# Low halves of the last two units on VectorE, a later last output projection, and the last value moves issued by ScalarE

## The chip, the cores and the metric

The kernel runs on one core of one Trainium2 chip. The metric is the device time of one execution in microseconds (us), the median of several runs. In the profile PE is the matrix engine (TensorE), PEld its weight load, DVE is VectorE, ACT is ScalarE, POOL is GpSimd, and SP is SyncE, which issues all DMA transfers of the kernel before. "SPq" is SP's queue of DMA issues.

## The reference

The inputs are x and ctx of 64 x 128 x 256 (batch, channels, time), all in float32. The block is a gated cross attention followed by a gated spiking feed-forward layer:

```python
q = Wq @ layernorm(x) + bq;  k = Wk @ ctx + bk;  v = Wv @ ctx + bv     # 8 heads of 16 channels
q, k = rope(q), rope(k)                                                # on half of each head
p = softmax(q k^T / 4);  a = Wo @ (p v) + bo
x = x + tanh(g_xattn) * a
h = relu(layernorm(x) @ W_fc^T) ** 2                                   # 1024 hidden features
y = h @ W_proj^T
x = x + tanh(g_ffn) * (spikes counted over 5 steps driven by y) / 5
```

## The kernel before

The batch is cut into 32 units (`UNITS`) of two batch rows. Each unit passes through a software pipeline seven iterations deep, and each iteration has 64 slots. The table `SCHEDULE` gives every step a slot on its engine, `place` turns it into a position in the whole run (an iteration offset `ahead` and the slot), and each engine walks through all slots and emits what is `due`. So the tables fix the order of instructions on each engine by hand; semaphores alone tie the engines together. `FIRST` and `LAST` can shift a step for the first or last four units (`EDGE`); both are empty before. A unit is called here by its number, u0 to u31.

The steps of a unit that matter for the end of the run, in the order of the data:

- **Attention end.** `v_products` (L859) fills a bank that ACT copies to `usb` in two halves (`copy_u`, L547). SP then issues four small DMAs that gather the softmax sums (`move_sums`, L334), and four that bring the values to `oc` (`move_v`, L341). DVE takes the reciprocal of the sums (L661), SP writes them to a scratch buffer in DRAM (`put_sums`, L348), and spreads them back over partitions into `rec` with four DMAs (`spread_sums`, L354). POOL multiplies, `on = oc * rec` (`gated`, L428).
- **Output projection.** PE multiplies `on` by the gated Wo (`project_out`, step `wo`, L795); DVE adds bias and residual into x2 (step `x2`, L700) and takes its statistics.
- **Turn.** PE transposes x2 (`turn`, L804), ACT writes the high half `xh` (L515), DVE the low half `xl` (L717).
- **Feed-forward.** The four `first_product` chunks (step `fc`, L879) give hidden features. For each chunk f ACT does relu (L447), square (L454) and the rounded high part `hid_hi` (`high_half`, L460), and POOL the remainder, `hid_lo = hid - hid_hi` (`low_half`, L401). PE then does two `second_product` halves for each chunk (step `proj`, L895, six matmuls for each half, eight halves for each unit).
- **Spikes.** ACT copies y (L509), DVE counts (L621, four of L626) and forms the output `fo` (L633), SP stores it (L358).

The squares of chunk f and the relus reuse two buffers, so `square` of chunk f waits until the low half of chunk f-2 is done. The first products and the output projection share the banks `ga` and `gb`.

The order of PE around the change, in iteration slots counted from the start of iteration 32 (unit in brackets):

```
fc0 (u30) 52, fc1 53, fc2 56, fc3 60, proj0 (u30) 61, wo (u31) 67, proj1 (u30) 68, proj2 69,
proj3 75, proj4 84, proj5 85, proj6 95, turn (u31) 104, proj7 (u30) 104, fc0 (u31) 116
```

On DVE: xl (u30) 19, reciprocal (u31) 23, counts of u29 at 26, 27, 31, 44, 46 and `fo` at 60, then x2 (u31) 67. On POOL: low halves 0 and 1 (u30) 39, `gated` (u31) 60, low halves 2 and 3 (u30) 71 and 77. On ACT: the second half of `usb` (u31) 9, xh (u30) 17, y (u29) 28, relu of chunk 0 (u30) 41.

Of the kernel before, what the change touches and what calls it, by code (L numbers as in the profile page):

```python
# [5 lines left out]
F32 = mybir.dt.float32  # L6
# [102 lines left out]
FIRST = {  # L109
}  # L110
LAST = {
}


# [20 lines left out]
def build(nc, x, ctx_in, gx, gf, wq, wk, wv, wo, bq, bk, bv, bo, wfc, wproj, cos, sin, eye, out,  # L135
# [7 lines left out]
    with ctx:  # L143
# [9 lines left out]
        def sem(name):  # L153
# [84 lines left out]
            sem(n) for n in ("sums_in", "rsums_done", "rsums_out", "rec_in"))  # L238
        on_done, wo_mm, x2_done = (sem(n) for n in ("on_done", "wo_mm", "x2_done"))
        xt_mm, xh_done, xl_done = sem("xt_mm"), sem("xh_done"), sem("xl_done")  # L240
        fc_mm, relu_done, hid_done, hi_done, lo_done, proj_mm, y_out = (
            sem(n) for n in ("fc_mm", "relu_done", "hid_done", "hi_done", "lo_done", "proj_mm", "y_out"))
        count_step, fo_done = sem("count_step"), sem("fo_done")
        stored = [sem("stored0"), sem("stored1")]

        def iterations(eng, body, once=lambda i: None):
            for i in range(-LEAD, UNITS + LAG):
                body(i)
                once(i)

        def vector_splits(u):

# [33 lines left out]
        @block.sync  # L286
        def _(sp):
            def once(i):

                if i == -LEAD:  # L290
                    for n, src in enumerate((wq, wk)):
                        sp.dma_start(wqk_sb[:, n, :], src).then_inc(s_wqk, 16)
                    for dst, src in ((bq_sb, bq), (bk_sb, bk), (bv_sb, bv), (bo_sb, bo)):
                        sp.dma_start(dst[:, :], src.rearrange("(c a) -> c a", a=1)).then_inc(s_small, 16)
                    for n, g in enumerate((gx, gf)):
                        sp.dma_start(gates[:, n:n + 1],
                                     g.rearrange("(a n) -> a n", a=1).to_broadcast([128, 1])
                                     ).then_inc(s_small, 16)
                    for dst, src in ((cos_sb, cos), (sin_sb, sin), (wv_sb, wv), (wo_sb, wo), (eye_sb, eye)):
                        sp.dma_start(dst[:, :], src).then_inc(s_w, 16)  # L300
                    sp.dma_start(wfc_sb, wfc.rearrange("(n p) f -> p n f", p=128)).then_inc(s_ffn, 16)
                    sp.dma_start(wproj_sb, wproj.rearrange("(n p) f -> p n f", p=128)).then_inc(s_ffn, 16)
                    sp.wait_ge(s_const, 1)
                    for p in range(2):
                        sp.dma_start(stack[p][KROWS:KROWS + 3, :, :, 1, :],
                                     ones[KROWS:KROWS + 3, :].unsqueeze(1).to_broadcast([3, NB * H, T])
                                     ).then_inc(s_ones, 16)

            def stack_parts(u, b):

                wait(sp, p3_done, u.count(1, 1))

                wait(sp, score_mm, u.count(ITEMS, (b + 1) * H - 2 * ITEMS))
                cols = slice(b * T, (b + 1) * T)
                for n, (qp, kp) in enumerate(zip(Q_PARTS, K_PARTS)):
                    sp.dma_start(stack[u.par][n:KROWS:6, b, :, :, :],
                                 parts[:, qp:kp + 4:3 + kp - qp, cols]).then_inc(stacked[u.par][b], 16)

            def body(i):
                for s in range(SLOTS):  # L320
                    if u := due(i, s, 3, "load_x"):
                        wait(sp, xn_done, u.count(1, -1))
                        sp.dma_start(xa[u.par][:, :, :], x_u[u.k]).then_inc(x_in[u.par], 16)
                    if u := due(i, s, 3, "load_ctx"):
                        wait(sp, v_mm, u.count(1, -1))
                        sp.dma_start(ca[u.par][:, :, :], c_u[u.k]).then_inc(c_in[u.par], 16)
                    if u := due(i, s, 0, "load_residual"):
                        wait(sp, x2_done, u.count(1, -1))
                        sp.dma_start(xr[u.par][:, :, :], x_u[u.k]).then_inc(xr_in[u.par], 16)
                    if u := due(i, s, -1, "move_sums"):  # L330

                        wait(sp, u_out, u.count(2, 2))
                        for j in range(4):
                            sp.dma_start(sums[32 * j:32 * j + 32, :],  # L334
                                         usb[32 * j + D:32 * j + D + 1, :, :, :].rearrange("p g b t -> p (g b t)")
                                         ).then_inc(sums_in, 16)
                    if u := due(i, s, -1, "move_v"):
                        wait(sp, u_out, u.count(2, 2))
                        wait(sp, on_done, u.count(1, 0))
                        for j in range(4):  # L340
                            sp.dma_start(oc[32 * j:32 * j + 32, :],  # L341
                                         usb[32 * j:32 * j + D, :, :, :].rearrange("p g b t -> p (g b t)")
                                         ).then_inc(oc_in, 16)
                    if u := due(i, s, -1, "put_sums"):

                        wait(sp, rsums_done, u.count(1, 1))
                        wait(sp, rec_in, u.count(64, 0))
                        sp.dma_start(scratch.rearrange("j g n -> (j g n)").rearrange("(p n) -> p n", p=128),  # L348
                                     rsums[:, :]).then_inc(rsums_out, 16)
                    if u := due(i, s, -1, "spread_sums"):  # L350
                        wait(sp, rsums_out, u.count(16, 16))
                        wait(sp, on_done, u.count(1, 0))
                        for j in range(4):
                            sp.dma_start(rec[32 * j:32 * j + 32, :],  # L354
                                         scratch[j].unsqueeze(0).to_broadcast([D, 2, W])).then_inc(rec_in, 16)
                    if u := due(i, s, -3, "store"):
                        wait(sp, fo_done, u.count(1, 1))
                        sp.dma_start(out_u[u.k], fo[u.par][:, :, :]).then_inc(stored[u.par], 16)  # L358
                    for b in range(NB):
                        if u := due(i, s, 2, "stack", b):  # L360
                            stack_parts(u, b)
                    if u := due(i, s, 1, "stack_max"):
                        wait(sp, m3_done, u.count(1, 1))
                        for n in range(3):
                            sp.dma_start(stack[u.par][KROWS + n:KROWS + n + 1, :, :, 0, :],
                                         mparts[:, n, :]).then_inc(m_stacked[u.par], 16)

            iterations(sp, body, once)
            for p in range(2):
                sp.wait_ge(stored[p], 16 * UNITS // 2)  # L370
# [3 lines left out]
        def _(pool):  # L374
# [20 lines left out]
                nc.gpsimd.tensor_tensor(rs[:, :], ve[:, :], minus_half[:, :], ALU.pow  # L395
                                        ).then_inc(rs_done, 1)

            def low_half(u, f):
                wait(pool, hi_done, u.count(FCH, f + 1))
                wait(pool, proj_mm, u.count(FCH, f + 1 - FCH))  # L400
                nc.gpsimd.tensor_tensor(hid_lo[:, f, :, :], hid[f % 2],  # L401
                                        hid_hi[:, f, :, :].bitcast(F32), ALU.subtract).then_inc(lo_done, 1)

            def body(i):
                for s in range(SLOTS):
                    if (u := due(i, s, 2, "scaled")) and not vector_splits(u):
# [12 lines left out]
                    if u := due(i, s, 3, "rs1"):  # L419
                        inverse_deviation(u, mv1, ve1, rs1, mv1_done, ve1_done, rs1_done, xn_done)  # L420
                    for f in range(FCH):
                        if u := due(i, s, -2, "low", f):
                            low_half(u, f)
                    if u := due(i, s, -1, "gated"):
                        wait(pool, oc_in, u.count(64, 64))
                        wait(pool, rec_in, u.count(64, 64))
# [8 lines left out]
        def _(act):  # L435
# [14 lines left out]

            def square(u, f):
                wait(act, relu_done, u.count(FCH, f + 1))
                wait(act, lo_done, u.count(FCH, f - 1))
                nc.scalar.activation(hid[f % 2], relu[f % 2], ACT.Square  # L454
                                     ).then_inc(hid_done, 1)

# [84 lines left out]
            def copy_u(u, b):  # L541

                wait(act, pv_mm, u.count(GROUPS, 2 * b + 2))
                if b == 0:
                    wait(act, sums_in, u.count(64, 0))
                    wait(act, oc_in, u.count(64, 0))
                nc.scalar.activation(usb[:, :, b, :], u_bank[:, :].rearrange("p (g t) -> p g t", g=2),  # L547
                                     ACT.Copy).then_inc(u_out, 1)

            iterations(act, body, once)  # L550

# [2 lines left out]
        def _(dve):  # L554
# [101 lines left out]
            def body(i):  # L656
                for s in range(SLOTS):
# [57 lines left out]
                    if u := due(i, s, -2, "xl"):  # L715
                        wait(dve, xh_done, u.count(1, 1))
                        nc.vector.tensor_tensor(  # L717
                            xl[u.par][:, :, :], ga[:, :].rearrange("p (n c) -> p n c", n=2),
                            xh[u.par][:, :, :].bitcast(F32), ALU.subtract).then_inc(xl_done, 1)
                    for n in range(STEPS + 1):  # L720
                        if u := due(i, s, -3, "count", n):
                            count_spikes(u, n)
# [16 lines left out]
        def _(pe):  # L739
# [144 lines left out]

            def second_product(u, f, half):
                if half == 0:
                    wait(pe, lo_done, u.count(FCH, f + 1))
                    if f == 0:
                        wait(pe, y_out, u.count(1, 0))
                        if u.k == 0:  # L890
# [77 lines left out]
```

## Time and profile before

| what | value |
|---|---|
| median of 3 runs | 993.16 us (989.56 to 993.30) |
| the profiled execution's own time | 992.65 us |
| its span, first to last instruction | 990.8 us |
| mean granted clock of PE | 0.981 |
| busy: PE, DVE, ACT, POOL | 905.7, 809.6, 709.2, 634.2 us |
| PE waits of over 1 us after the first 100 us | two: 1.09 us near 111 us and 3.37 us before `wo` of u31 |

Times in the rows are from the start of the span. A row of the chain gives start, duration, what ran. A row of an engine's timeline gives start, duration (of the whole group, where "x4" says that four were merged), engine, line, operation and tiles, and in brackets how long the engine had sat idle and what ended that.

### The profile page before, as it was taken

What the parts mean: (1) busy time and instruction counts of PE and PEld (TensorE: products, weight loads), DVE (VectorE), ACT (ScalarE), POOL (GpSimd) and SP (SyncE); (2) the same over time, 40 slices, a digit from 0 to 9 for tenths busy, and PEclk for the clock granted to TensorE, in tenths of its full rate; (3) what the DMA queues carried; (4) which work ended last, traced back from release to release, by engine and by line L of the source; (5) the groups of instructions that cost most, each with busy time, mean ns of one, the idle gap of its engine ahead of it and who ended that gap; (6) DMA issues with size and microseconds to landing.
All of it is one profiled execution on the core that took longest, in us unless ns stands there. A gap on an engine that the chain in (4) does not pass through costs nothing.

```text
span 990.8 us, 21972 instructions
## 1 busy us (share of the span) xinstructions
PE 905.7 (91%) x7882; PEld 700.2 (71%) x7882; DVE 809.6 (82%) x1490; ACT 709.2 (72%) x1283; POOL 634.2 (64%) x390
## 2 busy tenths in 40 slices
PE   1758999999999999999999999999999999999986
PEld 1334677777777777777777777777777777788766
DVE  4699788888988888889888888898888889887533
ACT  2246777787778777878787777787777878787753
POOL 1535676776777767667767776677676767762342
PEclk9778999999999999999999999999999999999999
DMA  5424444443444444434444443444444444434110
GB/s 151 113 66 120 118 123 120 112 109 106 111 130 119 106 122 113 105 103 119 131 108 112 123 114 97 109 123 118 111 123 112 104 106 115 131 84 104 53 38 22
DMA packets 168642, 106.57 MB, mean 108 GB/s; under 512 B 25590, under 2 KB 160086, under 8 KB 168534
## 3 DMA queue, kind: packets, MB, share of 16 engines
q1 hardware_dynamic: 168534, 105.17, 40.8%
q8 instruction: 63, 1.03, 0.4%
q14 instruction: 45, 0.37, 0.1%
HBM read 36.11 MB, written 8.91 MB: 45 GB/s over the span
## 4 chain that ended last, share of the span: by engine, by line
DVE 31%; POOL 20%; PE 18%; issue 15%; ACT 9%; SPq 3%; DMA 1%; ACTq 0%; POOLq 0%; DVEq 0%
DVE cnt L626 12%; DVE mx L667 11%; POOL scaled L261 9%; POOL qk L270 6%; PE u_bank L859 4%; POOL hid_lo L401 4%; PE max L826 3%; PE score L842 3%; PE y_bank L895 3%; ACT qk L482 2%; DVE st L599 2%; ACT xn_hi L473 2%; ACT xh L515 2%; ACT probs L533 2%; ACT hid_hi L460 1%
## 5 line engine op out<-in xcount | busy, mean ns | idle before, releaser
L667 DVE TENSOR_REDUCE mx<-max 128x2 f32<-128x512 f32 x512 | 331.9, 683 | 38.0 <-PE max L826 35.8
L533 ACT ACTIVATE probs<-score 128x512 f32<-128x512 f32 x512 | 290.0, 595 | 99.7 <-PE score L842 92.7
L401 POOL TENSOR_TENSOR hid_lo<-hidden,hid_hi 128x512 fp32r<-128x512 f32 x128 | 201.1, 1571 | 168.9 <-ACT hid_hi L460 165.7
L826 PE MATMUL max<-stack 96*128 96x256 bf16 x1024 | 198.5, 282 | 32.6 <-DVE mx L667 29.2
L842 PE MATMUL score<-stack 99*128 99x256 bf16 x1024 | 176.9, 275 | 1.5 <-DMA stack<-mparts 1.5
L895 PE MATMUL y_bank<-wproj_hi,hid_hi 128*128 128x256 f32 x512 | 169.2, 331 | 0.0
L261 POOL TENSOR_TENSOR scaled<-qk,cos_sb 64x1024 f32<-64x1024 f32 x31 | 105.0, 3386 | 70.9 <-ACT qk L478 70.9
L826 PEld LDWEIGHTS max<-stack 96*128 96x128 bf16 x1024 | 74.1, 99 | 100.7 <-DVE mx L667 61.9
L626 DVE SCALAR_TENSOR_TENSOR cnt<-y_sb,cnt 128x512 f32<-128x512 f32 x128 | 143.3, 1120 | 0.5
L895 PE MATMUL y_bank<-wproj_hi,hid_lo 128*128 128x256 f32 x512 | 143.7, 281 | 0.0
L895 PE MATMUL y_bank<-wproj_lo,hid_hi 128*128 128x256 f32 x512 | 143.3, 280 | 0.0
L680 DVE TENSOR_TENSOR turned<-qk,sin_sb 32x1024 f32<-32x1024 f32 x64 | 92.7, 1449 | 58.3 <-ACT qk L478 57.2
L859 PE MATMUL u_bank<-probs,vp 128*32 128x256 f32 x2048 | 139.1, 390 | 0.0
L842 PEld LDWEIGHTS score<-stack 99*128 99x128 bf16 x1024 | 94.8, 98 | 25.6 <-issue 8.9
L895 PEld LDWEIGHTS y_bank<-wproj_hi,hid_hi 128*128 128x128 f32 x512 | 97.1, 190 | 11.4 <-issue 8.7
L895 PEld LDWEIGHTS y_bank<-wproj_hi,hid_lo 128*128 128x128 f32 x512 | 97.6, 191 | 8.7 <-issue 7.4
L895 PEld LDWEIGHTS y_bank<-wproj_lo,hid_hi 128*128 128x128 f32 x512 | 97.0, 189 | 0.0
L275 POOL TENSOR_TENSOR qk<-qk,parts 128x1024 f32<-128x1024 f32 x31 | 66.5, 2144 | 36.2 <-ACT parts L492 36.2
L859 PEld LDWEIGHTS u_bank<-probs,vp 128*32 128x32 f32 x2048 | 54.0, 110 | 47.9 <-issue 22.1
L454 ACT ACTIVATE hidden<-hidden 128x512 f32<-128x512 f32 x128 | 80.3, 627 | 1.0
L270 POOL TENSOR_TENSOR qk<-scaled,turned 64x1024 f32<-64x1024 f32 x31 | 73.1, 2359 | 12.2 <-DVE turned L680 12.2
L460 ACT ACTIVATE hid_hi<-hidden 128x512 fp32r<-128x512 f32 x128 | 80.2, 627 | 0.1
(97 smaller groups left out, 1832.5 us busy)
## 6 DMA issues: line engine op xcount, KB each, us to landing
stack<-parts SPq DMA_DIRECT2D x384, 128.0 KB, 2.5
xa<-in_x SPq DMA_DIRECT2D x32, 256.0 KB, 3.0
ca<-in_ctx SPq DMA_DIRECT2D x32, 256.0 KB, 3.0
xr<-in_x SPq DMA_DIRECT2D x32, 256.0 KB, 2.9
oc<-usb SPq DMA_DIRECT2D x128, 64.0 KB, 2.5
rec<-scratch SPq DMA_DIRECT2D x128, 64.0 KB, 2.2
out<-fo SPq DMA_DIRECT2D x32, 256.0 KB, 2.3
sums<-usb SPq DMA_DIRECT2D x128, 4.0 KB, 2.1
```

What stands on the lines that cost most here:

```text
L261: arith.tensor_tensor(scaled[:, :, :].rearrange("p n (b t) -> p (n b) t", b=NB), qk[u.par][0:H * ROT, :, :].rearrange("p n (b t) -> p (n b ...
L270: arith.tensor_tensor(qk[u.par][0:H * ROT, :, :], scaled[:, :, :], turned[:, :, :], ALU.add).then_inc(rope_done, 1)
L401: nc.gpsimd.tensor_tensor(hid_lo[:, f, :, :], hid[f % 2], hid_hi[:, f, :, :].bitcast(F32), ALU.subtract).then_inc(lo_done, 1)
L460: nc.scalar.activation(hid_hi[:, f, :, :], hid[f % 2], ACT.Copy).then_inc(hi_done, 1)
L533: nc.scalar.activation(probs[:, n % 8, :, :], score_bank[n % 2][:, :].rearrange("p (n t) -> p n t", n=2), ACT.Exp, scale=1.0 / D ** 0.5).t ...
L626: nc.vector.scalar_tensor_tensor(out=cnt[n % 2][:, :], in0=y, scalar=thresholds[n], in1=cnt[(n - 1) % 2][:, :], op0=ALU.is_gt, op1=ALU.add ...
L667: nc.vector.tensor_reduce(mx[u.par][:, :, n // H, n % H], max_bank[n % 2][:, :].rearrange("p (n t) -> p n t", n=2), AX.X, ALU.max, negate= ...
L680: nc.vector.tensor_tensor(turned[dst:dst + half, :, :].rearrange("p n (b t) -> p (n b) t", b=NB), qk[u.par][src:src + half, :, :].rearrang ...
L826: last = nc.tensor.matmul(max_bank[n % 2][:, half * T:(half + 1) * T], q[0:KROWS, half * 128:half * 128 + 128], k[0:KROWS, :], start=True, ...
L842: last = nc.tensor.matmul(score_bank[n % 2][:, half * T:(half + 1) * T], k[0:KROWS + 3, half * 128:half * 128 + 128], q[0:KROWS + 3, :], s ...
L859: last = nc.tensor.matmul(u_bank[32 * j:32 * j + 32, top * T:(top + 1) * T], vp[u.par][:, 2 * b + half, 4 * top + j, :], probs[:, (4 * g + ...
L895: last = nc.tensor.matmul(y_bank[:, b * T:(b + 1) * T], hh[:, f, half, b * C:(b + 1) * C], w[:, 2 * f + half, :], start=(f == 0 and half = ...
```

## The change

Three things change, for the last units only. `LAST` moves the low halves of u30 eleven slots ahead and the output projection of u31 nineteen slots back, so that it stands behind `proj5` of u30 instead of behind `proj0`. The low halves of u30 and u31 are done by DVE and no longer by POOL, with a semaphore of their own (`lo_last`), on which `square` and `second_product` then wait. And the four DMAs that bring the values of u31 to `oc` are issued by ACT right behind its second copy to `usb`, no longer by SP.

```diff
 LAST = {
+    "low": (0, 0, -11, 0), "wo": (0, 0, 0, 19),
 }
+        def move_values(eng, u):
+            wait(eng, u_out, u.count(2, 2))
+            wait(eng, on_done, u.count(1, 0))
+            for j in range(4):
+                eng.dma_start(oc[32 * j:32 * j + 32, :],
+                              usb[32 * j:32 * j + D, :, :, :].rearrange("p g b t -> p (g b t)")
+                              ).then_inc(oc_in, 16)
+
+        def vector_halves(u):
+            return u.k >= UNITS - 2
+
+        def low_half(eng, arith, u, f, done):
+            wait(eng, hi_done, u.count(FCH, f + 1))
+            wait(eng, proj_mm, u.count(FCH, f + 1 - FCH))
+            arith.tensor_tensor(hid_lo[:, f, :, :], hid[f % 2], hid_hi[:, f, :, :].bitcast(F32),
+                                ALU.subtract).then_inc(done, 1)
+
+        def wait_low(eng, n):
+            own = FCH * (UNITS - 2)
+            if n > own:
+                wait(eng, lo_last, n - own)
+            else:
+                wait(eng, lo_done, n)
...
-                    if u := due(i, s, -1, "move_v"):
-                        wait(sp, u_out, u.count(2, 2))
-                        wait(sp, on_done, u.count(1, 0))
-                        for j in range(4):
-                            sp.dma_start(oc[32 * j:32 * j + 32, :],
-                                         usb[32 * j:32 * j + D, :, :, :].rearrange("p g b t -> p (g b t)")
-                                         ).then_inc(oc_in, 16)
+                    if (u := due(i, s, -1, "move_v")) and u.k < UNITS - 1:
+                        move_values(sp, u)
...
-                        if u := due(i, s, -2, "low", f):
-                            low_half(u, f)
+                        if (u := due(i, s, -2, "low", f)) and not vector_halves(u):
+                            low_half(pool, nc.gpsimd, u, f, lo_done)
...
             def square(u, f):
                 wait(act, relu_done, u.count(FCH, f + 1))
-                wait(act, lo_done, u.count(FCH, f - 1))
+                wait_low(act, u.count(FCH, f - 1))
...
                 nc.scalar.activation(usb[:, :, b, :], u_bank[:, :].rearrange("p (g t) -> p g t", g=2),
                                      ACT.Copy).then_inc(u_out, 1)
+                if u.k == UNITS - 1 and b == 1:
+                    move_values(act, u)
...
+                    for f in range(FCH):
+                        if (u := due(i, s, -2, "low", f)) and vector_halves(u):
+                            low_half(dve, nc.vector, u, f, lo_last)
...
             def second_product(u, f, half):
                 if half == 0:
-                    wait(pe, lo_done, u.count(FCH, f + 1))
+                    wait_low(pe, u.count(FCH, f + 1))
```

The new order on DVE for u30 is: counts 0 and 1 of u29, low halves 0 and 1 of u30, counts 2, 3 and 4 of u29, low half 2, `fo` of u29, low half 3, x2 of u31. For u31 it is: counts 0, 1, 2 of u30, low halves 0 and 1 of u31, counts 3 and 4 and `fo` of u30, low halves 2 and 3.

## Rows read from the trace of the kernel before

**Rows 1.** The page, part 1: busy time, share and instructions of each engine.

```profile
PE 905.7 (91%) x7882; PEld 700.2 (71%) x7882; DVE 809.6 (82%) x1490; ACT 709.2 (72%) x1283; POOL 634.2 (64%) x390
```

**Rows 2.** The chain that ended last, 948 us to the end: start, us, what.

```profile
948.51 0.61 ACT usb L547
...
951.66 0.59 SPq L341
...
957.11 0.55 SPq L354
...
963.75 5.76 PE y_bank L895 x36
...
977.31 5.94 PE y_bank L895 x48
```

**Rows 3.** Timeline of PE, 952 to 981 us.

```profile
952.60 0.39 PE L879 MATMUL gb<-xh,wfc_hi 128*128 128x256 f32 x1 [0.71 <-DVE xl L717]
...
962.63 1.13 PE L795 MATMUL ga<-on,wo_gated 128*128 128x512 f32 x2 [3.37 <-POOL on L428]
...
969.35 0.60 PE L804 MATMUL ga<-eye_sb,x 128*128 128x128 f32 x4
...
971.36 0.39 PE L879 MATMUL gb<-xh,wfc_hi 128*128 128x256 f32 x1 [0.71 <-DVE xl L717]
...
980.16 0.38 PE L895 MATMUL y_bank<-wproj_hi,hid_hi 128*128 128x256 f32 x1
```

**Rows 4.** Timeline of ACT, 951 to 958 us.

```profile
951.23 0.60 ACT L515 ACTIVATE xh<-ga 128x512 fp32r<-128x512 f32 x1 [2.12 <-PE ga L804]
...
957.76 0.63 ACT L460 ACTIVATE hid_hi<-hidden 128x512 fp32r<-128x512 f32 x1
```

**Rows 5.** Timeline of DVE, 951 to 965 us.

```profile
951.86 0.69 DVE L717 TENSOR_TENSOR xl<-ga,xh 128x512 fp32r<-128x512 f32 x1 [5.90 <-ACT xh L515]
...
953.38 2.87 DVE L626 SCALAR_TENSOR_TENSOR cnt<-y_sb,cnt 128x512 f32<-128x512 f32 x4
956.29 0.75 DVE L633 SCALAR_TENSOR_TENSOR fo<-cnt,gates,x 128x512 f32<-128x512 f32 x1
963.79 0.75 DVE L700 SCALAR_TENSOR_TENSOR x<-ga,bias_o,xr 128x512 f32<-128x512 f32 x1 [6.75 <-PE ga L795]
```

**Rows 6.** Timeline of POOL, 958 to 981 us.

```profile
958.47 1.29 POOL L401 TENSOR_TENSOR hid_lo<-hidden,hid_hi 128x512 fp32r<-128x512 f32 x1 [0.23 <-ACT hid_hi L460]
961.31 1.26 POOL L428 TENSOR_TENSOR on<-oc,rec 128x512 f32<-128x512 f32 x1 [1.56 <-issue]
...
978.82 2.54 POOL L401 TENSOR_TENSOR hid_lo<-hidden,hid_hi 128x512 fp32r<-128x512 f32 x2 [0.30 <-ACT hid_hi L460]
```

**Rows 7.** Timeline of SP's queue, 949 to 956 us.

```profile
949.14 2.42 SPq L334 DMA_DIRECT2D sums<-usb  x4
951.66 3.53 SPq L341 DMA_DIRECT2D oc<-usb  x4
955.29 0.53 SPq L348 DMA_DIRECT2D scratch<-rsums  x1
```

**Rows 8.** Windows: length, then PE, PEld, DVE, ACT, POOL busy, PE clock, DMA.

```profile
110.00:115.00 5.00, 3.92 (x38) 2.26 (x39) 4.33 (x10) 3.72 (x7) 3.38 (x2) 1.00 0.63 178
...
964.00:965.00 1.00, 1.00 (x7) 1.00 (x7) 0.96 (x3) 0.00 (x0) 1.00 (x1) 0.51 0.00 0
```

**Rows 9.** Timeline of PE near 111 us: its second longest wait after 100 us.

```profile
111.08 0.39 PE L826 MATMUL max<-stack 96*128 96x256 bf16 x2 [1.09 <-DVE mx L667]
```

**Rows 10.** Timeline of DVE and POOL near 914 us.

```profile
914.13 1.28 POOL L401 TENSOR_TENSOR hid_lo<-hidden,hid_hi 128x512 fp32r<-128x512 f32 x1 [14.04 <-ACT hid_hi L460]
...
914.38 1.58 DVE L626 SCALAR_TENSOR_TENSOR cnt<-y_sb,cnt 128x512 f32<-128x512 f32 x1
```

**Rows 11.** Single lines, whole run: ns min/median/max, first and last start us.

```profile
L626 DVE SCALAR_TENSOR_TENSOR cnt<-y_sb,cnt x128: 679/692/2160, 144.4 to 986.8; 128x512 f32<-128x512 f32 x128
...
L732 DVE TENSOR_TENSOR xn_lo<-xn,xn_hi x32: 671/673/692, 8.1 to 868.8; 128x512 fp32r<-128x512 f32 x32
...
L341 SPq DMA_DIRECT2D oc<-usb x128: 582/595/1797, 90.6 to 953.6; - x128
```

More of the change, by code:

```diff
@@ L240, in build @@
         xt_mm, xh_done, xl_done = sem("xt_mm"), sem("xh_done"), sem("xl_done")
-        fc_mm, relu_done, hid_done, hi_done, lo_done, proj_mm, y_out = (
-            sem(n) for n in ("fc_mm", "relu_done", "hid_done", "hi_done", "lo_done", "proj_mm", "y_out"))
+        fc_mm, relu_done, hid_done, hi_done, lo_done, lo_last, proj_mm, y_out = (
+            sem(n) for n in ("fc_mm", "relu_done", "hid_done", "hi_done", "lo_done", "lo_last", "proj_mm",
+                             "y_out"))
         count_step, fo_done = sem("count_step"), sem("fo_done")
@@ L396, in inverse_deviation @@
                                         ).then_inc(rs_done, 1)
[L398 to L402, printed above, removed]
             def body(i):
```

## The prediction

> **What bounds the kernel now.** I read the page's busy times first. They show PE in use for 91% of the span and every other engine with slack [rows 1], so PE sets the pace of the middle. The change touches only u30 and u31, whose affected work lies behind 948 us. So the question is what sets the last 42 us, and that is read from the chain of waits for that stretch, and then from each engine's timeline, to see who stood in whose way.
>
> The chain [rows 2] runs from ACT's last copy to usb, through SP's issues of sums, values, scratch and spread, to POOL's gated product. PE sits idle for 3.37 us and starts wo of u31 at 962.63 [rows 3]. Then come 36 matmuls of u30 (proj1 to proj6) in 5.76 us, and only then the turn of u31 at 969.35. DVE had x2 ready long before: 963.79 plus 0.75 is 964.54 [rows 5]. So the turn stood 4.8 us behind second products that nobody needed yet. After the turn comes the tail that nothing shortens: fc of u31 from 971.36, 48 second products to 983.25, the counts and the store.
>
> **Moving wo behind proj5.** With wo at time W, x2 follows at W + 1.16 and ends at W + 1.91 [rows 3, 5]. One half product (proj6, 6 matmuls, 5.94 / 48 x 6 = 0.74 us, [rows 2]) lies between, hidden by the x2 chain. The turn starts at W + 1.95, and from turn to fc it is 2.01 us as before (971.36 - 969.35, [rows 3]). So fc of u31 starts at W + 3.96, where it was W + 8.73. The gain of this step is 4.77 us, if W were the same. Of it 36 x 0.124 = 4.45 us is matmul time at full clock, and 5.76 - 4.45 = 1.3 us is the low clock into which PE fell after the 3.37 us of idleness (granted 0.51, the lower level of 1.2 GHz, [rows 8]).
>
> **Where W goes.** In the new order wo waits for proj0 to proj5 of u30, so for low halves 0, 1, 2 on DVE. Call F the start of fc0 of u30, before 952.60 [rows 3].
>
> - The high half of chunk 1 ends at 957.76 + 0.63 = 958.39, so F + 5.79 [rows 4]. The low half on DVE has no row of its own; the nearest is xn_lo, the same subtraction on the same shape and types: 0.67 us, 32 times within 0.02 [rows 11]. I take 0.69 with the start gap. Low half 1 ends at F + 6.52.
> - Then counts 2, 3 and 4 of u29 stand ahead of low half 2: 3 x 0.73 = 2.19 us (four took 2.87, [rows 5]). They were done in an idle stretch before; this is the new queueing. Low half 2 ends at F + 6.52 + 2.19 + 0.72 = F + 9.43, and proj4 starts at F + 9.47. Without any wait it would have started at F + 5.8 + 4 x 0.74 = F + 8.8.
> - proj4 and proj5 take 1.42 (12 matmuls at 0.118), so W = F + 10.9.
>
> **The four issues by ACT.** ACT's second usb copy ends at 949.12 [rows 2], and its next instruction is xh of u30, which started at 951.23 when the turn was done [rows 4]. No ACT issue is in this trace. The nearest rows are SP's: median 0.595, longest 1.80 [rows 11]; four sums took 2.42 [rows 7]. With these ACT is free at about 951.60, and xh, xl and F of u30 come 0.37 later: F = 952.97. The bounds are 0 (issues under 0.5 us each) and 2.7 us, if ACT's four and SP's four took turns at 0.6 each (949.15 + 8 x 0.6 = 953.95). I take 0.37, since SP's own issues run back to back at one steady price. Queued behind ACT's issues are xh of u30, y of u29, and through xh all of u30's feed-forward.
>
> What this buys: SP no longer spends 951.66 to 955.19 on oc [rows 7]. The reciprocal (behind xl) ends at about 953.3, scratch is issued then instead of at 955.29, two us sooner. gated started 4.2 us after the first spread issue (961.31 - 957.11, [rows 2, 6]), so it moves to about 959.3 and ends at 960.6. W waits for F + 10.9 = 963.9 anyway, so these two us come to nothing.
>
> **A collision.** gated on POOL at 959.3 to 960.6 now falls on DVE's low half 1 and counts 2 and 3 (from 958.8). Near 914 us a count beside a POOL low half took 1.58 us [rows 10] against 0.68 alone [rows 11]: 0.90 more. Before, gated ran while DVE was idle. I put in 0.90; the bounds are 0 and one whole gated product, 1.26 [rows 6]. Then proj4 starts at 952.97 + 9.47 + 0.90 = 963.34 and W = 964.77 instead of 962.63: 2.14 later.
>
> The rows near 914 agree with a rule of the Trainium skill, page "SBUF — State Buffer", section "Who interferes with whom": a DVE instruction with two SBUF inputs and a GpSimd instruction that reads SBUF hold one shared port in turn, each for its whole length. By that rule the price could be the whole 1.26 us instead of 0.90, and the sum below would be -1.6 instead of -1.9.
>
> **The last unit.** Relative to fc0 of u31, low half 1 ends at + 6.52, counts 3 and 4 and fo of u30 take 0.73 + 0.73 + 0.78 (fo is 0.75, [rows 5]), low half 2 ends at + 9.48, and proj4 starts at + 9.49. Before it started at 980.16 - 971.36 = + 8.80 [rows 3], POOL's low half 2 having started at 978.82 [rows 6]. So DVE, though twice as fast at the subtraction, gives it 0.69 us later, as fo stands ahead of it. Behind proj4 nothing else is late: low half 3 ends 0.7 after low half 2, two half products take 1.4. The bounds are 0 and one more contended count, 0.9.
>
> **The sum.** + 2.14 (wo later) - 4.77 (turn right behind it) + 0.69 (low half 2 of u31) = -1.94 us. Against the profiled execution's own time of 992.65 that is 990.7. The median shown is 993.16, half a us higher, from which it is 991.2. I take 991.0.
>
> **The rivals.**
>
> - *No collision* (chance 0.17): gated slips between DVE's instructions. Then -2.8 us, about 990.1. For it: the 0.90 is from one pattern and POOL may start where DVE is waiting for the high half. Against it: from 959.5 on DVE is busy without a gap.
> - *The clock stays low* (0.13): PE now waits about 1.8 us for low half 2 (961.6 to 963.3). A wait of 1.09 us at 111 left the granted clock at 1.00 [rows 8, 9], that of 3.37 us halved it. If 1.8 also does, wo and the turn run slow, up to 1.3 us as before: -0.6 us, about 992.3.
> - *A wait takes the place of the one removed* (0.10): the gain of 4.77 is used up by W, as low half 2 stands behind more on DVE than I count, the mechanism being DVE's order. It needs 1.9 us more in front of it, which two more contended counts (1.8) would nearly give: change about 0, 993.
> - *ACT's issues become the bound, and it is slower* (0.10): ACT must issue while SP does. With turns at 0.6 each, xh of u30 comes 2.7 us late, that is 2.3 beyond my 0.37, and the sum is +0.4, about 993.3. It decides from 1.15 us for each ACT issue on (xh at 953.5). If each took the longest of SP's, 1.80, ACT is free at 956.4, and the kernel is 2.9 us slower, 995.8. For it: one oc issue in the very stretch took 1.63, and with ACT and SP together more are in flight. Against it: SP's sums were steady at 0.59.
>
> The Trainium skill, page "DMA: Bandwidth & Descriptors", section "Queues, rings and completion order", says that SP and ACT have no descriptor generator of their own. If that means turns, it is the +0.4 of the last rival. No row here shows ACT issuing.
>
> **How the numbers follow.** My forecast has 0.45, the rivals 0.50, and 0.05 is left for what I have not seen. A time differs measurably from no change beyond about 0.5%, 5 us here; all cases but the extreme of the last rival lie within it. The cases give -2.8 to +0.4 around 993.16 or 992.65. The three runs themselves spread over 3.7 us, more than the effect, so the range has to take that in: 988.3 to 993.6. Faster by over 0.5% would need 5 us, more than the 4.77 us of the whole step, so only the runs' spread gives it: 0.06. Slower by as much would need each ACT issue to pass 2 us: 0.02. Within: 0.92.
>
> **What would show each step.** In the profile after: four ACT issues from 949.15 to about 951.6, and xh of u30 right behind; scratch issued near 953.3 and gated near 959.3; one of counts 2 to 4 of u29 at about 1.6 us; proj4 of u30 near 963.3; wo near 964.8, with no wait for gated; the turn 1.95 us behind it; fc of u31 near 968.7; the last second product ending near 981.3 instead of 983.25; the span near 988.9. I am wrong if xh of u30 starts after 952.5, if the granted clock falls between 962 and 972, or if fc of u31 starts more than 4.3 us after wo.

## The result, and the profile after

The changed kernel takes 991.19 us (median of 22 runs, 988.27 to 992.47) against 993.10 us for the kernel before (22 runs, 989.56 to 995.36). The ratio is 0.998, with a 95% interval from 0.9971 to 0.9989: 1.9 us less, in an interval of about 1.1 to 2.9 us. The forecast was 991.0 us and -1.94 us. Its range, 988.3 to 993.6 us, also holds "no change", so the median alone hardly tests the mechanism; the comparison of single steps below does.

The two profiled executions alone would not have shown it: their spans are 990.8 and 990.6 us. The windows of the first 100 us show a likely part of the reason. Both programs do the same there, but PE was granted different clocks. Here is the kernel before, and then the changed one (length, busy times of PE, PEld, DVE, ACT, POOL, the PE clock, DMA):

```profile
0.00:50.00 50.00, 21.97 (x60) 10.56 (x61) 29.25 (x50) 12.08 (x17) 18.05 (x23) 0.86 0.47 131
50.00:100.00 50.00, 35.11 (x248) 18.17 (x249) 46.59 (x71) 26.00 (x44) 24.29 (x15) 0.83 0.36 95
```

```profile
0.00:50.00 50.00, 21.38 (x62) 10.31 (x62) 29.78 (x51) 12.08 (x17) 18.04 (x23) 0.73 0.50 131
50.00:100.00 50.00, 37.27 (x236) 20.11 (x240) 46.12 (x70) 26.09 (x44) 23.64 (x15) 0.74 0.36 92
```

ACT's last copy to usb, which no version here touches, began at 948.51 us before and at 950.17 after; over the profiles of this study it lies between 944.94 and 950.47. The early clock does not explain all of that: two kernels whose first 100 us had the same clocks, 1.00 and 0.90 (the first two experiments below), began this copy at 947.35 and 944.94. So a span mixes a few us from ahead of the change with the effect. I therefore measure **the tail**: from the start of that copy to the end of the last fo. It was 988.26 - 948.51 = 39.75 us before, and is 987.33 + 0.75 - 950.17 = 37.91 us after: **-1.84 us**. A second profile of the changed kernel gave 37.92. Times "after the copy" below count from the start of that copy.

Timeline of PE in the changed kernel (L899 is the first product, L915 the second, L815 wo, L824 the turn), to be set beside [rows 3]:

```profile
955.01 0.38 PE L899 MATMUL gb<-xh,wfc_hi 128*128 128x256 f32 x1 [1.46 <-DVE xl L734]
...
965.19 0.38 PE L915 MATMUL y_bank<-wproj_hi,hid_hi 128*128 128x256 f32 x1 [1.44 <-DVE hid_lo L267]
...
966.70 1.02 PE L815 MATMUL ga<-on,wo_gated 128*128 128x512 f32 x2
...
968.66 0.63 PE L824 MATMUL ga<-eye_sb,x 128*128 128x128 f32 x4 [0.24 <-DVE x L717]
...
970.70 0.38 PE L899 MATMUL gb<-xh,wfc_hi 128*128 128x256 f32 x1 [0.71 <-DVE xl L734]
...
979.98 0.39 PE L915 MATMUL y_bank<-wproj_hi,hid_hi 128*128 128x256 f32 x1 [0.53 <-DVE hid_lo L267]
```

PE's wait of 3.37 us for POOL is gone. In its place stand two waits for DVE's low half 2, 1.44 us in u30 and 0.53 us in u31, and fc of u30 waits 1.46 instead of 0.71. The turn follows wo by 1.96 us. The granted clock stayed at its upper level, 1.00 or 2.4 GHz, in every window of 1 us from 948 to 985 (two longer windows of the same trace, to be set beside [rows 8]):

```profile
964.00:966.00 2.00, 0.81 (x6) 0.81 (x7) 2.00 (x4) 0.00 (x0) 0.00 (x0) 1.00 0.00 0
966.00:968.00 2.00, 2.00 (x14) 1.52 (x13) 0.64 (x2) 0.00 (x0) 0.00 (x0) 1.00 0.37 131
```

Timeline of ACT, [rows 4] before. The four issues take 2.73 us, and xh stands right behind them:

```profile
950.17 0.60 ACT L562 ACTIVATE usb<-u_bank 128x512 f32<-128x512 f32 x1 [1.55 <-PE u_bank L879]
950.80 2.73 ACTq L257 DMA_DIRECT2D oc<-usb  x4
953.64 0.60 ACT L530 ACTIVATE xh<-ga 128x512 fp32r<-128x512 f32 x1 [2.87 <-PE ga L824]
```

Timeline of DVE, [rows 5] before, and of POOL, [rows 6] before. The three counts ahead of low half 2 take 3.10 us, and POOL's gated product lies inside them:

```profile
961.43 3.10 DVE L643 SCALAR_TENSOR_TENSOR cnt<-y_sb,cnt 128x512 f32<-128x512 f32 x3
964.46 0.68 DVE L267 TENSOR_TENSOR hid_lo<-hidden,hid_hi 128x512 fp32r<-128x512 f32 x1
```

```profile
962.52 1.47 POOL L443 TENSOR_TENSOR on<-oc,rec 128x512 f32<-128x512 f32 x1 [13.02 <-issue]
```

SP's queue, [rows 7] before. Scratch is issued 5.1 us after the copy instead of 6.8, but the spread, which waits for it to land, follows only 3.06 us later, where it was 1.82:

```profile
955.27 0.34 SPq L369 DMA_DIRECT2D scratch<-rsums  x1
958.33 2.45 SPq L375 DMA_DIRECT2D rec<-scratch  x4
```

### The profile page after: what moved, and what is told of

Same layout as the page of the kernel before. It is cut to its first block, busy times and chain, and to the rows that moved or that the text cites. A ratio compares the mean times of both kernels' runs of the same rounds, so it can differ in the third digit from the quotient of the medians.

```text
span 990.6 us, 21972 instructions
## 1 busy us (share of the span) xinstructions
PE 906.7 (92%) x7882; PEld 700.3 (71%) x7882; DVE 817.5 (83%) x1498; ACT 708.7 (72%) x1283; POOL 622.9 (63%) x382
## 4 chain that ended last, share of the span: by engine, by line
DVE 33%; POOL 20%; PE 18%; issue 15%; ACT 10%; ACTq 0%; DMA 0%; POOLq 0%; SPq 0%; DVEq 0%
DVE cnt L643 13%; DVE mx L684 12%; POOL scaled L287 9%; POOL qk L296 6%; POOL hid_lo L267 5%; PE u_bank L879 5%; PE max L846 3%; PE score L862 3%; ACT qk L497 2%; DVE st L616 2%; PE y_bank L915 2%; ACT xn_hi L488 2%; ACT probs L548 2%; ACT xh L530 2%; ACT hid_hi L475 2%
## 5 line engine op out<-in xcount | busy, mean ns | idle before, releaser
L267 POOL TENSOR_TENSOR hid_lo<-hidden,hid_hi 128x512 fp32r<-128x512 f32 x120 | 189.7, 1581 | 151.6 <-ACT hid_hi L475 146.1
L915 PE MATMUL y_bank<-wproj_hi,hid_hi 128*128 128x256 f32 x512 | 168.4, 329 | 2.0 <-DVE hid_lo L267 2.0
L643 DVE SCALAR_TENSOR_TENSOR cnt<-y_sb,cnt 128x512 f32<-128x512 f32 x128 | 146.5, 1144 | 0.5
L915 PE MATMUL y_bank<-wproj_hi,hid_lo 128*128 128x256 f32 x512 | 143.0, 279 | 0.0
L915 PE MATMUL y_bank<-wproj_lo,hid_hi 128*128 128x256 f32 x512 | 142.6, 279 | 0.0
L915 PEld LDWEIGHTS y_bank<-wproj_hi,hid_hi 128*128 128x128 f32 x512 | 96.4, 188 | 13.7 <-issue 8.7
L915 PEld LDWEIGHTS y_bank<-wproj_hi,hid_lo 128*128 128x128 f32 x512 | 96.8, 189 | 8.7 <-issue 7.4
L915 PEld LDWEIGHTS y_bank<-wproj_lo,hid_hi 128*128 128x128 f32 x512 | 96.3, 188 | 0.0
```

Of the source, the lines that this page charges most:

```text
L267: arith.tensor_tensor(hid_lo[:, f, :, :], hid[f % 2], hid_hi[:, f, :, :].bitcast(F32), ALU.subtract).then_inc(done, 1)
L643: nc.vector.scalar_tensor_tensor(out=cnt[n % 2][:, :], in0=y, scalar=thresholds[n], in1=cnt[(n - 1) % 2][:, :], op0=ALU.is_gt, op1=ALU.add ...
L915: last = nc.tensor.matmul(y_bank[:, b * T:(b + 1) * T], hh[:, f, half, b * C:(b + 1) * C], w[:, 2 * f + half, :], start=(f == 0 and half = ...
```

## The experiments

My theory: the new order alone, wo of u31 behind second products and low half 2 of u30 ahead of the gated product, earns everything; the four issues by ACT and the low halves on DVE each take some of it back. The rival: the three parts need one another, and each earns. Each edit below is made on the changed kernel. All tails come from one profile each. Two kernels were profiled twice, and their tails differ by 0.01 and 0.21 us, so I read differences below 0.3 us as nothing.

**The value moves back on SP.**

```diff
-                    if (u := due(i, s, -1, "move_v")) and u.k < UNITS - 1:
+                    if u := due(i, s, -1, "move_v"):
                         move_values(sp, u)
...
-                if u.k == UNITS - 1 and b == 1:
-                    move_values(act, u)
```

> The changed kernel with the value moves of the last unit back on SP. Measured by the tail, from the start of ACT's last copy to usb to the end of the last fo (39.75 us before, 37.91 after the change). Theory: the issues by ACT only delay xh of u30 and buy nothing, since wo waits for low half 2. Then xh of u30 starts 2.7 us after the usb copy instead of 3.5, and the tail is 36.4 to 37.6 us (the upper end if POOL's gated product and DVE's low half 2 collide). Rival: the earlier sums chain is part of the gain; then the tail is 38.3 us or more.

Measured: tail 36.20 us; 989.54 us over 10 runs, ratio to the kernel before 0.9971 (0.9955 to 0.9988), which by itself would not tell this kernel from the changed one. By the tails the issues by ACT cost the changed kernel 1.7 us: 0.75 as xh of u30 came later, 0.96 as the collision fell on a count. xh of u30 starts 2.71 us after the copy, as before the change. Timeline of DVE: the gated product (at 12.84 after the copy) now meets fo, which nothing urgent waits for, and the three counts take 2.14 instead of 3.10 us.

```profile
957.87 2.14 DVE L641 SCALAR_TENSOR_TENSOR cnt<-y_sb,cnt 128x512 f32<-128x512 f32 x3
959.92 0.69 DVE L267 TENSOR_TENSOR hid_lo<-hidden,hid_hi 128x512 fp32r<-128x512 f32 x1
960.52 1.78 DVE L648 SCALAR_TENSOR_TENSOR fo<-cnt,gates,x 128x512 f32<-128x512 f32 x1
```

**The low halves back on POOL**, in the shifted order.

```diff
         def vector_halves(u):
-            return u.k >= UNITS - 2
+            return False
...
-            own = FCH * (UNITS - 2)
+            own = FCH * UNITS
```

> The changed kernel with the low halves of u30 and u31 back on POOL (in the shifted order, ahead of the gated product). Theory: on DVE the halves stand behind counts and collide with POOL, so on POOL, though slower one by one, they are ready earlier: proj4 of u30 waits not at all, the tail is 36.0 us. Rival: the faster subtraction on DVE earns (1.29 against 0.69 us each): the tail is 38.5 us or more.

Measured: tail 36.02 us; 986.53 us over 4 runs, ratio 0.9932 (0.9905 to 0.9959). The slower engine gives the halves sooner, since nothing stands ahead of them: low half 2 of u30 ends 13.6 us after the copy instead of 15.0, and PE has no wait of over 0.1 us for a low half. POOL timeline of this kernel (its copy to usb began at 944.94):

```profile
957.22 1.30 POOL L267 TENSOR_TENSOR hid_lo<-hidden,hid_hi 128x512 fp32r<-128x512 f32 x1 [0.27 <-ACT hid_hi L475]
```

**Both undone: the order alone.**

> Of the change only the order is kept: wo of u31 behind proj5 of u30, and low half 2 of u30 ahead of the gated product on POOL; halves on POOL, moves on SP. Theory: the order alone earns everything and the two moves to other engines take some of it back: the tail is 35.2 us, 2.7 under the changed kernel and 4.5 under the kernel before, whose ratio would be 0.995. Rival, that the three parts need one another: 38 us or more.

Measured: tail 35.29 us, 988.65 us over 10 runs, ratio 0.9952 (0.9936 to 0.9968). The same kernel again, beside the changed one on one chip:

> The order-only kernel once more (wo behind proj5, low half 2 of u30 ahead of the gated product, all else as in the kernel before): tail 35.3 us, ratio to the kernel before 0.995 to 0.996.

> The changed kernel itself, for comparison on the same chip: tail 37.9 us, ratio to the kernel before 0.998.

Measured: tail 35.50 us, 986.98 us over 6 runs, ratio 0.9934 (0.9922 to 0.9947); the changed kernel beside it has tail 37.92, 990.82 us over 12 runs, ratio 0.9973 (0.9962 to 0.9985). The two intervals do not meet: the order alone beats the whole change. The 6.5 us that it gained in the whole run (5.3 to 7.7 by the interval) are more than the 4.25 of its tail; where the rest comes from is not shown. Its PE timeline has no wait of over 0.1 us between fc of u30 and fc of u31 but the usual one for xl (from the profile with the tail of 35.29):

```profile
962.53 1.02 PE L813 MATMUL ga<-on,wo_gated 128*128 128x512 f32 x2
...
964.49 0.63 PE L822 MATMUL ga<-eye_sb,x 128*128 128x128 f32 x4
...
966.53 0.39 PE L897 MATMUL gb<-xh,wfc_hi 128*128 128x256 f32 x1 [0.71 <-DVE xl L732]
```

**wo alone**, with halves on POOL in their old slots and moves on SP.

```diff
 LAST = {
-    "low": (0, 0, -11, 0), "wo": (0, 0, 0, 19),
+    "wo": (0, 0, 0, 19),
 }
```

> Of the change only wo of u31 behind proj5 of u30. Theory: low half 2 of u30 now stands behind the gated product on POOL, so proj4 waits until 15.4 us after the usb copy, and the tail is 37.8 us, about that of the whole change. Rival, that without DVE's low halves the late wo only trades one wait for another: 39.5 us or more.

Measured: tail 37.55 us; 991.96 us over 10 runs, ratio 0.9985 (0.9968 to 1.0003), so the gain of 2.2 us stands on the tail alone. PE waits 2.16 us for the low half 2 that now stands behind the gated product:

```profile
964.55 0.38 PE L913 MATMUL y_bank<-wproj_hi,hid_hi 128*128 128x256 f32 x1 [2.16 <-POOL hid_lo L267]
```

**The low halves on DVE alone** (`LAST` keeps only "low"; moves on SP).

> Of the change only the low halves of u30 and u31 on DVE (u30's eleven slots ahead); wo and the moves as before. Theory: wo is still set by POOL's gated product and keeps its 14.1 us after the usb copy, but in u31 low half 2 comes 0.5 us later behind fo: tail 40.2 us, 0.4 slower than the kernel before. Rival, that the halves on DVE help: tail under 39.4 us.

Measured: tail 40.56 us, 0.81 slower than before, where I expected 0.4. 0.5 of it is the later low half 2 of u31 as expected; the rest is the sums chain, which varies by itself: SP issued the value moves in 3.84 us instead of 3.53, and wo started 14.43 after the copy instead of 14.12. (The order alone had them in 2.50 us in one profile and in 3.81 in the other.)

**The issues by ACT alone** (`LAST` empty, halves on POOL).

> Of the change only the four issues by ACT. Theory: scratch is issued sooner, the gated product starts at 12.35 us after the usb copy instead of 12.80, and here wo waits for it, so the tail is 39.3 us, 0.45 faster, while xh of u30, 0.75 later, is hidden. Rival, that xh's delay shows: 40.5 us.

Measured: tail 37.68 us, 2.07 faster than before, where I expected 0.45. wo came 0.51 sooner as expected. The other 1.55 is the clock. In the kernel before PE waited 3.37 us for the gated product, and the products behind it ran at half clock; here it waits 2.11 us, and they run at the upper level. The turn follows wo by 5.17 us (before 6.72). PE's wait is shorter by 1.26 us for two reasons: wo comes 0.51 sooner, and PE arrives 0.75 later, as xh does. So, starting from the kernel before, the issues by ACT earn about as much as the whole change; only in the new order, which has no long wait left, do they cost. PE timeline and windows of this kernel:

```profile
963.17 1.12 PE L814 MATMUL ga<-on,wo_gated 128*128 128x512 f32 x2 [2.11 <-POOL on L442]
...
968.34 0.60 PE L823 MATMUL ga<-eye_sb,x 128*128 128x128 f32 x4
```

```profile
964.00:966.00 2.00, 2.00 (x17) 1.87 (x16) 1.59 (x5) 0.00 (x0) 1.59 (x2) 1.00 0.00 0
966.00:968.00 2.00, 2.00 (x20) 2.00 (x19) 0.49 (x4) 0.00 (x0) 0.00 (x0) 1.00 0.00 0
```

The kernel with DVE's halves alone, with a wait of 3.70 us, shows the other side; its turn came 6.76 us behind wo:

```profile
964.90 1.55 PE L813 MATMUL ga<-on,wo_gated 128*128 128x512 f32 x2 [3.70 <-POOL on L443]
...
971.66 0.60 PE L822 MATMUL ga<-eye_sb,x 128*128 128x128 f32 x4
```

```profile
966.00:968.00 2.00, 2.00 (x10) 1.75 (x9) 1.48 (x4) 0.00 (x0) 0.00 (x0) 0.50 0.39 135
```

**The gated product held back**, to take the collision out of the counts.

```diff
                         wait(pool, wo_mm, u.count(1, 0))
+                        if u.k == UNITS - 1:
+                            wait(pool, lo_last, 3)
```

> The changed kernel, with POOL's gated product of u31 held back until DVE's low half 2 of u30 is done, so that it meets none of the counts ahead of it. Theory: without the collision counts 2 to 4 take 2.2 us instead of 3.1, low half 2 is 0.9 earlier and so is wo: tail 37.0 us. Rival, that the counts were slow for another reason: 37.9 or more.

Measured: tail 37.36 us, where I expected 37.0. The three counts took 2.14 us instead of 3.10, so the collision is shown, and low half 2 came 0.97 earlier. But POOL, held back to 14.18 after the copy, ended at 15.82, and wo then waited for it instead of for proj5: 0.66 of the 0.97 was earned, and 0.55 shows in the tail. Now low half 3 was the one that met POOL:

```profile
959.20 2.14 DVE L645 SCALAR_TENSOR_TENSOR cnt<-y_sb,cnt 128x512 f32<-128x512 f32 x3
961.25 0.68 DVE L267 TENSOR_TENSOR hid_lo<-hidden,hid_hi 128x512 fp32r<-128x512 f32 x1
961.86 0.74 DVE L652 SCALAR_TENSOR_TENSOR fo<-cnt,gates,x 128x512 f32<-128x512 f32 x1
962.52 1.78 DVE L267 TENSOR_TENSOR hid_lo<-hidden,hid_hi 128x512 fp32r<-128x512 f32 x1
```

**DVE's low halves ahead of the counts**, by slots given for single steps.

```diff
+MOVED = {("low", 2, 30): 2078, ("low", 3, 30): 2093, ("low", 2, 31): 2155, ("low", 3, 31): 2171}
...
+    if (step, n, k) in MOVED:
+        return MOVED[step, n, k]
     slot = (k - ahead) * SLOTS + SCHEDULE[step][n]
```

> The changed kernel with DVE's low half 2 of u30 ahead of counts 2 to 4 of u29 and low half 3 between counts 3 and 4, and in u31 low half 2 ahead of counts 3 and 4 and low half 3 ahead of fo. Theory: proj4 of u30 and of u31 wait no longer (u31: 8.8 us after its first fc instead of 9.28), wo starts 1.4 us earlier, of which x2, now behind more on DVE, gives back 0.3 to 1.2: tail 36.3 to 37.2 us. Rival, that DVE's order is not the cause of proj4's wait: 37.9.

Measured: tail 37.16 us. proj4 no longer waits in either unit, and wo starts 14.83 after the copy, 1.70 sooner. But x2 is now behind counts 2 to 4, low half 3 and fo on DVE; the turn waits 1.48 us for it:

```profile
962.88 1.02 PE L819 MATMUL ga<-on,wo_gated 128*128 128x512 f32 x2
...
966.46 0.63 PE L828 MATMUL ga<-eye_sb,x 128*128 128x128 f32 x4 [1.48 <-DVE x L721]
```

In both orders tried, something on the path stands behind other work in DVE's queue. An order with x2 ahead of fo was not tried. On POOL the same low halves have no such neighbours.

**A rebuilt tail**, halves on POOL in the old order.

```diff
 LAST = {
-    "low": (0, 0, -11, 0), "wo": (0, 0, 0, 19),
+    "wo": (0, 0, 0, 9), "turn": (0, 0, 0, -19),
 }
...
+                        move_values(sp, u, range(2) if u.k == UNITS - 1 else range(4))
...
                                      rsums[:, :]).then_inc(rsums_out, 16)
+                        if u.k == UNITS - 1:
+                            move_values(sp, u, range(2, 4))
```

> Built from the findings: halves on POOL in the old order, value moves on SP, but two of the four behind the write of scratch; wo of u31 behind proj3 and the turn of u31 behind proj4 of u30. Theory: scratch is issued at 4.6 us after the usb copy, the first spread at 6.4 to 7.7 (by how long scratch takes beside the value moves), the gated product starts at 11.2 to 11.9 and wo at 12.7 to 13.3; three half products fill the 2 us between turn and fc and add 0.4: tail 34.0 to 34.6 us, against 35.3 for the order alone. Rival, that scratch does not land before 8.0 us whatever is done: the gated product stays at 12.3 or later, tail 35.3 or more.

Measured: tail 35.10 us; 987.63 us over 6 runs, ratio 0.9936 (0.9922 to 0.9951). The order alone, on the same chip, had 0.9934 and tails of 35.29 and 35.50, so no gain over it can be told from noise. I expected 34.0 to 34.6. The step that failed is the early scratch: issued at 4.59, its spread came only at 7.97 after the copy, and the gated product at 12.33. wo started at 13.65.

**All four value moves behind scratch**, otherwise the same.

> The rebuilt tail with all four value moves behind the write of scratch. In eight kernels so far the first spread was issued 8.0 to 8.6 us after the usb copy whether scratch was issued at 5.1 or at 6.8. Theory: scratch takes longer while value moves are in flight; with none in flight it lands 1.8 us after its issue at 4.6, and the first spread follows the fourth value move at 7.7. Rival, that the scratch write is slow for its early issue alone, from the sums: it lands at 7.5 us or later, 3 us after its issue.

Measured: tail 35.20 us. Scratch was issued 4.58 us after the copy, at 953.16, with no value move issued before it, and took 3.0 us to land, as the rival said. But the value moves behind it were issued while it was under way, so this run does not decide between theory and rival. The spread, at 8.19, then also had the fourth value move ahead of it. SP's queue of this kernel:

```profile
953.16 0.34 SPq L369 DMA_DIRECT2D scratch<-rsums  x1
953.60 3.07 SPq L257 DMA_DIRECT2D oc<-usb  x4
956.77 2.44 SPq L377 DMA_DIRECT2D rec<-scratch  x4
```

## Why the prediction was right, point by point

| step | forecast | measured |
|---|---|---|
| xh of u30 later through ACT's issues | 0.37 | 0.75 |
| fc of u30 to low half 2 done, collision of 0.90 in it | 10.33 | 10.13 |
| proj4 to wo | 1.42 | 1.51 |
| wo, after the copy, later by | 2.14 | 2.41 (14.12 to 16.53) |
| wo to fc of u31 | 3.96 | 4.00 |
| fc of u31 to proj4 of u31 | 9.49, that is + 0.69 | 9.28, that is + 0.48 |
| sum | -1.94 | 2.41 - 4.73 + 0.48 = -1.84 |

- **What sets the end** was right: the turn of u31 stood behind second products, and wo close ahead of the turn saves 4.7 us. The order alone gave -4.46 us, the whole change -1.84.
- **A wait for low half 2** was inside the forecast as the price of DVE's queue, about 1.8 us, and it came with 1.44. Slots ahead of the counts removed it. The rival, that a new wait uses up the whole 4.77 us, did not occur.
- **The issues by ACT** were mis-sized: the term of 0.37 us measured 0.75. I took SP's steady 0.6 for each; ACT's took 0.68 and the next instruction came 0.1 later. The rival of eight issues in turns, 2.7 us, did not occur: SP's sums took 2.42 us beside them, as before. The price at which that rival turns the sum to zero is by my own terms 1.10 us for each issue, (951.60 + 1.94 - 949.15) / 4, and not 1.15.
- **The early scratch** came to less than the 2 us that I gave it. It was issued 1.7 sooner and landed 1.2 us slower, so the gated product started 0.45 sooner (12.35 after the copy, against 12.80). This hid in the forecast, since wo does not wait for it; but it placed the collision, which I put at low half 1 and counts 2 and 3, and which fell on count 4 behind them, with 0.96 us (3.10 - 2.14) for my 0.90.
- **The last unit** was over-sized by 0.2 us: two counts take 1.41, not 1.46, the counts start 0.08 before low half 1 ends (977.12 against 976.51 + 0.69), and low half 2 starts 0.08 before fo ends.
- **The clock** did not fall, as forecast. Its size within the 4.77 us was 1.55 us and not 1.3 (6.72 - 5.17 us from wo to turn). I had taken 0.124 us for a matmul, while behind each other they start every 0.118. This part of the gain does not need the new order: the issues by ACT alone earned it too.
- **What can be measured** was wrong: I put the least difference that runs can show at 0.5%, and 22 runs of each kernel showed 0.2% with an interval of 0.1% to either side.

So the mechanism was right and the sum came within 0.1 us, but that closeness is luck: 0.38 too little for ACT's issues stands against 0.2 and 0.2 too much on DVE.

What the parts are worth, in tails: the order alone 35.29; with ACT's moves 36.02 (+0.73, the delay of xh); with DVE's halves 36.20 (+0.91); with both 37.91 (+2.62). The 0.98 us beyond the sum of the two fits the collision (0.96), which occurs in the counts only when both are there: ACT's issues bring the gated product 0.5 forward and DVE's counts 0.75 back, until they meet. These prices hold in the new order. On the kernel before, ACT's issues alone were worth -2.07 and DVE's halves alone +0.81, so of my theory this much is left: the order earns more than the whole, and beside it both other parts cost. That they always cost is refuted for ACT's issues.

## What to carry to other kernels

Read for each engine what stands ahead of the instruction on the critical path: reordering the queues of PE and POOL earned 4.5 us here, while moving work to a faster engine and DMA issues to ACT took back 2.6, as the work stood in a longer line there, or made one. The same four issues earned 2.1 us where the old order still had its long wait, so the worth of a part is known only together with the order that it stands in. Price an offload by when its result comes, not by how long it takes. And when the effect is a fifth of a per cent, measure from an event that the change cannot touch: the tail repeats to 0.2 us, while single runs of one kernel spread over 3 to 7.

## What the runs showed of the hardware

- PE waits of 1.44, 2.11 and 2.16 us left the granted clock at 1.00; waits of 3.37 and 3.70 us were followed by a stretch at 0.50, the lower level of 1.2 GHz. Wo to turn then took 6.72 and 6.76 us, and 5.17 without it. These are single profiles, and no wait between 2.16 and 3.37 us was seen. Removing the last part of a long wait can so be worth more than its own length: wo came 0.51 us sooner, and the tail became 2.07 us shorter.
- DVE instructions with two SBUF inputs beside POOL's gated product took 0.96 (a count), 1.04 (fo, 1.78 against 0.74) and 1.10 us (a low half, 1.78 against 0.68) longer. The product itself took 1.47 to 1.70 us instead of 1.27 where it met a DVE instruction already running, and 1.28 us in the kernel with DVE's halves alone, where it started 0.08 us before fo. The Trainium skill, page "SBUF — State Buffer", section "Who interferes with whom", says that a DVE instruction with two SBUF inputs contends with a GpSimd instruction that reads SBUF, that the shared ports are an exclusive lock, and that issue order decides who blocks. The traces agree: whichever was second paid, DVE most of the 1.27 us.
- A DMA issued by ACT held ACT's next instruction for 0.68 us, one by SP held SP for 0.60. The Trainium skill, page "DMA: Bandwidth & Descriptors", section "Issuing engines are not separate DMA queues", calls the time to initiate a DMA usually small relative to the DMA itself. Here it was 0.68 us beside 2.5 us (the median) from issue to landing of a 64 KB transfer, and 2.73 us of ACT's time for the four.
- The 16 KB write of scratch to DRAM took 1.8 us from issue to landing when issued 6.8 us or more after the copy (three profiles), 2.4 to 2.7 at 5.75, and 2.7 to 3.4 when issued between 4.6 and 5.1. Having no value move ahead of it did not bring it back to 1.8. Whether the moves behind it in the queue did, or the time since the sums transfers, stays open; a kernel without value moves beside the write was not tried.
